# The second recurrent layer one step closer behind the first: input products at halves 14, 15, 17, 18

## What was changed

`LAG1` goes from 2 to 1, so each second-layer step stands two halves earlier: step 0 of a chunk is at half 3 where it was at half 5. The four input products of that chunk move from halves 14, 17, 18, 20 to 14, 15, 17, 18. The step-wise feed-forward of the last chunk (`tail_step`, `TAIL_OUT`) moves two halves earlier with `LAG1`. Chunk 14's last inner sum, its output product and the addition move to halves 19, 4 and 4 from 20, 6 and 6.

```diff
-LAG1 = 2
+LAG1 = 1
...
-INNER_END_AT = [(12, 2), (13, 1), (14, 1), (14, 2), (15, 1), (16, 1), (18, 1), (20, 1)]
-OUT_AT, OUT_END_AT = (11, 0), (6, 2)
+INNER_END_AT = [(12, 2), (13, 1), (14, 1), (14, 2), (15, 1), (16, 1), (18, 1), (19, 2)]
+OUT_AT, OUT_END_AT = (11, 0), (4, 1)
...
-L1_X_AT = [14, 17, 18, 20]
+L1_X_AT = [14, 15, 17, 18]
...
-FFN1_END_AT, FFN1_LAST_END_AT, FFN1_IN_AT = 10, 6, [8, 9]
+FFN1_END_AT, FFN1_LAST_END_AT, FFN1_IN_AT = 10, 4, [8, 9]
```

## The computation

```python
def step(carry, xw_t):                 # both LSTMs, 128 steps in order
    prev_h, prev_c = carry
    i, f, o, g = jnp.split(xw_t + prev_h @ Wh, 4, axis=1)
    next_c = sigmoid(f) * prev_c + sigmoid(i) * jnp.tanh(g)
    next_h = sigmoid(o) * jnp.tanh(next_c)
    return ((next_h, next_c), next_h)

# layer 0 ffn: pick one of 64 tiles per token, spline on 2 compressed values, layernorm
# layer 1 ffn:
s = jnp.einsum('btd,dm->btm', x, Win) + bin_
h = jax.nn.relu(s[..., None] * W1 + b1)
g = jnp.einsum('btmh,mh->btm', h, W2) + b2
out = jnp.einsum('btm,md->btd', g, Wout) + bout

x = x + _L0_ffn_ref(_L0_cond_ref(x, cond_1024, ...), ...)
x = x + _L1_ffn_ref(_L1_cond_ref(x, cond_1024, ...), ...)
```

## The kernel as it stood

| what | value |
| --- | --- |
| median of 3 runs | 320.44 us (320.38 to 320.69) |
| the profiled execution's own time | 320.76 us |
| its span in the trace | 319.0 us |
| PE (TensorE) busy | 286.1 us, 90% |
| DVE (VectorE) busy | 261.1 us, 82% |
| ACT (ScalarE) busy | 208.6 us, 65% |
| granted TensorE clock, 0 to 60 us / after | 0.89 / 0.50 |
| PE busy in 100 to 260 us | 99% |
| PE busy in 300 to 310 us | 42%; DVE 78% |
| chain that ended last | PE 55%, DVE 31%, ACT 7% |
| one recurrent weight product, L561 | 20 matmuls a step (12 with the high part of h, 8 with the low) |
| one inner sum of the second feed-forward, L1161 | 345 ns on DVE, 105 times |

### Profiler output for the unedited kernel

The page is one execution under the profiler, slowest core; times in us unless marked ns, Lnnn a source line. Parts: engine busy times, 40 slices in busy tenths (PEclk is TensorE's granted clock), DMA queues, the critical chain, the costliest instruction groups (busy, mean ns, idle before and its releaser), DMA issues.

```text
span 319.0 us, 14768 instructions
## 1 busy us (share of the span) xinstructions
PE 286.1 (90%) x5730; PEld 252.0 (79%) x5730; DVE 261.1 (82%) x1681; ACT 208.6 (65%) x857; POOL 93.4 (29%) x374
## 2 busy tenths in 40 slices
PE   5998888999999999999999999999999998867543
PEld 5566577889999989989899989999999997745432
DVE  3677778788989898989989898989898989774585
ACT  4545455477777777777777777777777777554441
POOL 4333334232323222232322232322232323221341
PEclk9999995555555555555555555555555555555555
DMA  4550000000000000000000000000000000000000
GB/s 136 150 163 13 2 2 3 2 4 4 2 13 2 11 5 10 4 12 3 11 5 10 2 13 3 11 4 10 3 11 6 10 3 6 10 1 10 2 10 17
DMA packets 7841, 5.62 MB, mean 18 GB/s; under 512 B 3416, under 2 KB 6747, under 8 KB 7771
## 3 DMA queue, kind: packets, MB, share of 16 engines
q1 hardware_dynamic: 7483, 4.41, 5.0%
q10 hardware_dynamic: 288, 0.27, 0.2%
HBM read 3.62 MB, written 1.05 MB: 15 GB/s over the span
## 4 chain that ended last, share of the span: by engine, by line
PE 55%; DVE 31%; ACT 7%; issue 4%; DMA 1%; POOL 0%; SPq 0%; DVEq 0%
PE pre L561 33%; PE pre L538 14%; DVE mixed L1057 6%; DVE h_high L1070 6%; DVE inner L1161 4%; DVE gates L1064 4%; ACT gates L824 3%; ACT cell_tanh L828 3%; DVE h_now L1075 2%; PE ps_b L704 2%; PE pre L613 2%; PE ps_a L582 2%; DVE one_hot L1146 1%; DVE inner L1158 1%; DVE y L1182 1%
## 5 line engine op out<-in xcount | busy, mean ns | idle before, releaser
L561 PEld LDWEIGHTS pre<-h_high,whb 128*128 128x128 bf16 x3048 | 113.2, 107 | 49.9 <-DVE h_high L1070 39.6
L561 PE MATMUL pre<-h_high,whb 128*128 128x16 f16 x3048 | 127.1, 177 | 22.5 <-DVE h_high L1070 21.5
L445 POOL TENSOR_TENSOR h_low<-h_now,h_high 128x16 f16<-128x16 f32 x256 | 57.7, 225 | 209.5 <-DVE h_now L1075 208.1
L561 PE MATMUL pre<-h_low,whb 128*128 128x16 f16 x2032 | 95.0, 176 | 0.1
L828 ACT ACTIVATE cell_tanh<-gates 128x16 f32<-128x16 f32 x256 | 55.3, 216 | 50.9 <-DVE gates L1064 40.5
L824 ACT ACTIVATE gates<-pre 128x64 f32<-128x64 f32 x256 | 56.7, 221 | 40.6 <-PE pre L561 36.8
L561 PEld LDWEIGHTS pre<-h_low,whb 128*128 128x128 bf16 x2032 | 73.8, 105 | 0.9 <-POOL h_low L445 0.2
L1057 DVE SCALAR_TENSOR_TENSOR mixed<-gates 128x48 f32<-128x48 f32 x256 | 53.5, 209 | 23.1 <-ACT gates L824 20.8
L538 PE MATMUL pre<-x_t,wx 128*128 128x128 f32 x192 | 71.8, 481 | 0.4 <-ACT x_t L876 0.4
L1070 DVE TENSOR_TENSOR h_high<-mixed,cell_tanh 128x16 f16<-128x16 f32 x256 | 45.2, 177 | 21.2 <-ACT cell_tanh L828 13.8
L836 ACT ACTIVATE relus<-s,kb,kw 128x128 f32<-128x128 f32 x120 | 57.9, 482 | 0.0
(11 more groups left out here) (182 smaller groups left out, 311.8 us busy)
## 6 DMA issues: line engine op xcount, KB each, us to landing
x_beta<-in_x_tokens SPq DMA_DIRECT2D x4, 256.0 KB, 4.2
x_t<-in_x_turned SPq DMA_DIRECT2D x5, 192.0 KB, 3.6
out_x<-o_tok SPq DMA_DIRECT2D x15, 64.0 KB
wh<-in_L_cond_Wh SPq DMA_DIRECT2D x2, 256.0 KB, 3.1
wx<-in_L_cond_Wx ACTq DMA_DIRECT2D x1, 256.0 KB, 3.3
wx<-in_L_cond_Wx SPq DMA_DIRECT2D x1, 256.0 KB, 3.5
x_t<-in_x_turned SPq DMA_DIRECT2D x1, 64.0 KB, 3.4
beta<-in_L_ffn_norm_beta SPq DMA_DIRECT2D x1, 64.0 KB, 3.3
```

The lines of the kernel that those rows point to most:

```text
L445: nc.gpsimd.tensor_tensor(h_low[l][p][:, now], h_now[l][:, :], h_high[l][p][:, now], ALU.subtract).then_inc(part_ready[l][1], 1)
L561: mm = pe.matmul(pre[l][p][:, q, s], whb[l][:, wp, g * D:(g + 1) * D], h_part_of(l, was, part, before), start=False, stop=True, skip_group ...
```

## Forecast, written ahead of the run

TensorE and the two recurrences were taken to limit the kernel together, with a floor of about 2.0 us per pair of halves. 320.4 + 6.6 (boundaries) - 1.2 (tail) = 325.8 us; forecast 325.5 us, range 321.8 to 327.5.

## Timing with the edit

Change in run time: +0.75%.

| | before | after |
| --- | --- | --- |
| median (6 runs each, side by side) | 320.42 us | 322.87 us |
| ratio, 95% interval | | 1.0075 (1.0062 to 1.0088) |
| span of the profiled execution | 319.0 us | 321.0 us |

The account below looks back on a forecast made before the run.

Parts of the forecast that it names:

- A pair of halves (one step of each layer) can't be shorter than about 2.0 us: Floor set by the chain PE, ACT, DVE; the pair at half 4 losing a product gives back 0.05 us at most.
- A product at half 15 costs 0.5 us at each boundary: The already full pair, 1.96 us, becomes about 2.5 us; 6.3 us over thirteen boundaries, perhaps 0.3 us at one before.
- TensorE has no idle time there: Between the first layer's steps at 204.69 and 206.65, 1.96 us apart, TensorE was taken to have no idle time.
- One step less in the tail, 2.24 us: The shorter lag takes one second-layer step out of the tail, a gain of 2.24 us.
- The relu and inner sum of chunk 14 ahead of the last knots, 1.0 us: Behind the last chunk's final input eviction, relu (0.48 us) and sum (0.35 us) delay its final knots: estimated 1.0 us.
- The strongest way to a faster kernel: Behind the boundary, later halves absorb the 0.5 us and only the tail step counts: 318.6 us; chance of faster 0.1.

## Looking back

### Why the prediction was right in its direction and wrong in its size

The kernel became slower, 320.42 to 322.87 us, because one of the second layer's four input products now stands at half 15 and none at half 4 of the next round: at half 4 a product cost nothing, at half 15 it costs. With that move alone the kernel took 323.50 us (+3.0). With one input product left out of both kernels, the second layer 17 steps behind the first (as after the change) took 319.82 us and 18 steps behind (as before) 320.54 us: the shorter lag is worth 0.7 us. Three lost and 0.7 gained make 2.3 of the 2.45 us.

- *A pair of halves (one step of each layer) can't be shorter than about 2.0 us, the time of the recurrence itself; a product under this floor is free.* Right. To leave out the product at half 4 of the kernel before changed the time by 0.06 us, and the pair stayed at 2.04 us (start to start of the gate activations). In the kernel after, TensorE waits 7.6 us for the recurrences between 60 and 270 us, where it had waited 2.0: the room that the product left stays empty.
- *A product at half 15 costs 0.5 us at each boundary, 6.3 us over thirteen and 0.3 us at one more.* This is the step that failed, in its size. The move alone cost 3.0 us, where 6.6 had been forecast. A round grew from 16.66 to 16.835 us, 0.175 us. The pair that holds the product did grow, start to start of the first layer's weight matmuls, from 1.96 to 2.40 us (+0.44, forecast +0.54). But the pair behind it shrank from 2.34 to 2.05 us (-0.29). That 2.34 had been read, silently, as TensorE work that would stay. It held waits: the second layer's step at half 1 stood at its own recurrence floor and began 0.06 us behind the end of its `h_high`, and the low part of the first layer's step waited for `h_low`. With the product at half 15 TensorE came later than the recurrences and filled the waits. Here the product cost its length less the free time up to the first layer's step at half 2: 0.57 less 0.41 us, against 0.175 us measured. With a product at half 16 instead, behind most of that free time, with the gap of 0.16 us behind the scores still to fill, the round took 16.98 us (+0.32), and the kernel 325.37 us.
- *TensorE has no idle time there.* Wrong, and the cause of the error. The profile's rows put no bracket for idle time ahead of these matmuls, and that was taken for no idle time. The same bias matmul is followed by the next step 0.21 us later in the kernel before and 0.09 us later after the change; the low score matmuls, 0.30 and 0.14; the step's low part follows its high part after 0.42 and 0.36. The Trainium skill (TensorE: Matmul & The Clock Gate, Part 2) says that the drain of one matmul overlaps the next one's fill. By that, the trace agrees: twelve matmuls of 177 ns each fit into a group of 0.49 us. A span in the profile can reach beyond the start of the next matmul (an input product's is 0.77 us long, and the next step starts 0.56 us behind its start), and short gaps vanish in it.
- *One step less in the tail, 2.24 us.* Too large. From round 16's scores to the last `h_high` the kernel after takes 2.29 us less, but that number is near the forecast by luck: 0.44 us of it is the delay of the scores by the product at half 15, which shows at the scores and is made up behind them. The shorter lag alone took 1.85 us off this stretch with a product at half 15 in both kernels, and 1.81 us with one product left out of both. The step that fell away had 2.24 us, and two earlier ones grew by 0.43 us together.
- *The relu and inner sum of chunk 14 ahead of the last knots, 1.0 us.* Right in kind, too large: the time from the last `h_high` to the end grew by 0.68 us. The relu (0.48 us) and the sum (0.35) hold the last knots up by 0.75 us, 1.25 us behind the last `s_last` in place of 0.50: VectorE waited 0.53 us for the relu and went on 0.27 us behind the start of the sum. With chunk 14's last two relus and sums one half earlier the end took 6.63 us in place of 7.39, and the step before it 0.31 us more.
- *Not in the sum: the second layer's first step, one pair earlier in round 2.* It cost about 0.6 us in the profiled execution. There a pair with one layer takes 1.97 us, and with both 2.2 to 2.5. In one step of the first layer the time from the gates to `h_high` went from 0.96 to 1.44 us, as the other layer's step and routing operations stand between its parts on VectorE, and one of its own operations took 0.45 us in place of 0.17. The Trainium skill (PSUM — Partial Sum Buffer, Engine vs sequencer instructions) says that VectorE's queue is strictly first in, first out; the trace agrees, the step's operations stand between `picked` and `away` just as the program has them.
- *The strongest way to a faster kernel: the late chain catches up and only the tail step counts.* The catching up was there, as half of it: 0.29 of 0.44 us in the next pair. The rest is not made up, for behind it both layers run at their floor (2.05, 2.06 and 2.04 us).

The sum by the trace: 2.3 us for the product at its new place (0.175 at each of thirteen boundaries), 0.2 us at the boundary before them, 0.6 us at the first step, 0.7 us behind the last step, less 1.85 us for the shorter tail, is 2.0 us, the difference of the spans. The medians differ by 2.45 us, and put the product alone at 3.0 us (2.2 to 3.2). How much the first step costs differed between executions: the first five pairs of round 2 took 0.6 us more than before the change in the profiled one, and 1.4 and 1.65 us more in two other executions with the same lag. In those two TensorE reached its higher clock level about 4 us later, by the spacing of its matmuls; that this is the reason was not tried.

### What to carry to other kernels

Where two recurrences share an engine, work is free as long as the pair that holds it stays under the recurrence's own time, and it costs where the pair is already full; look for the place first, and for the amount only then. Before a burst is priced at its full length, compare start to start with the same instructions elsewhere, also in the pair behind, for here pipelined matmuls hid gaps of 0.1 to 0.2 us that no idle figure showed. A step taken off the tail of a pipeline is put on at its front (0.6 us here), and the work that stood beside it makes other steps longer (0.43 us here): price both. And measure a stretch between marks that the change doesn't itself move.

### What the runs showed of the hardware

The granted clock in the records and the spacing of the matmuls don't agree in the first 40 us. Stretch 16 to 40 us of the kernel before, and then of the kernel before with one input product left out (columns: stretch, length, busy time and count of PE, PEld, DVE, ACT, POOL, granted clock, DMA share, GB/s):

```profile
16.00:40.00 24.00, 21.11 (x265) 15.09 (x264) 17.72 (x99) 11.92 (x46) 8.50 (x26) 1.00 0.21 59
```

```profile
16.00:40.00 24.00, 21.14 (x271) 15.11 (x271) 18.02 (x98) 12.00 (x47) 8.58 (x26) 0.50 0.21 59
```

One reads 1.00 (2.4 GHz), the other 0.50 (1.2 GHz), with the same busy time. The PE timeline of the kernel before shows which to believe:

```profile
38.40 0.77 PE L538 MATMUL pre<-x_t,wx 128*128 128x128 f32 x2
38.96 1.06 PE L613 MATMUL pre<-x_t,wx 128*128 128x256 f32 x2
...
42.44 0.47 PE L538 MATMUL pre<-x_t,wx 128*128 128x128 f32 x2
42.74 0.60 PE L613 MATMUL pre<-x_t,wx 128*128 128x256 f32 x2
```

The same product takes 0.56 us to the next start at 38.40 and 0.30 us at 42.44, while the record says full clock at both. So TensorE ran at the lower level there whatever the record said, and at the higher only from about 40 us to about 47. From 53 us on it is 0.56 to 0.58 us again, with a granted clock of 0.50; TensorE was busy 99% of the time between 100 and 260 us, and the granted clock was 0.50 from 60 us to the end in every run here.

The short spell at the higher level does not begin at the same time in every execution. The three high score matmuls of round 2 take 0.12 us to the low ones in the kernel before and 0.11 us in the kernel after, and 0.19 to 0.20 us in the other five traces, so in those TensorE was still at the lower level at 40.3 to 41.1 us. The input product at 42.6 to 43.2 us takes 0.30 us in two of the five (only the products moved; one product left out with lag 18), and still 0.56 to 0.57 us in the other three (one product left out with lag 17; the relus earlier; a product at half 16). In the two, the record read 0.50 up to 42 us and 0.88 and 0.91 from 42 to 44 us, in agreement with the spacing.
